# Routed expert stage: 24 of 39 token tiles processed in pairs of one expert, first layer computed transposed

### What does this kernel compute?

```python
x = x + tanh(g_xattn) * attention(layernorm(x), context)
xf = layernorm(x)                                     # 2048 x 256
# two shared experts, 256 -> 512 -> 256
sh = gelu(einsum('nd,sdh->snh', xf, sw1) + sb1)
shared_out = (einsum('snh,shd->nd', sh, sw2) + sb2.sum(0)) / 2
# eight routed experts, 256 -> 512 -> 256, two for each token
topv, topi = top_k(xf @ router_w + router_b, 2)
probs = softmax(topv)
comb = einsum('nke,nk->ne', one_hot(topi, 8), probs)
h = gelu(einsum('nd,edh->enh', xf, w1) + b1)
y = einsum('enh,ehd->end', h, w2) + b2
x = x + tanh(g_ffn) * (shared_out + einsum('ne,end->nd', comb, y))
```

### Which lines change?

The 39 slots become 6 single slots, 12 pairs (24 slots), and 9 single slots. The routing tables are built so that the two slots of a pair have the same expert. For a pair the rows of both slots are transposed side by side, the first layer's weights become the stationary operand and the 256 token columns the moving one, so the hidden layer comes out transposed in PSUM and GELU reads it there, in two halves; the back transposes of the hidden rows and the VectorE copy ahead of them are gone for these slots. The pair's first-layer weights (high and low, 512 KB each) are copied within SBUF by two DMAs into one of two fixed buffers ahead of each pair. These buffers lie where the low half of the shared experts' weights is, so that half (2 MB) is stored to DRAM before the routed stage and loaded back behind the last pair. The SyncE queue issues these copies between its table loads; GpSimd's order of gathers and scatters changes, with gathers up to three pairs ahead. Parts not shown widen other routing arrays and waits.

```diff
@@ -38,6 +38,10 @@
 TOPK = 2
 SLOT_TILES = TOK * TOPK // P + E - 1
 SLOTS = SLOT_TILES * P
+DOUBLES = (TOK * TOPK // P - E) // 2
+SINGLES = SLOT_TILES - 2 * DOUBLES
+DOUBLE0 = 6
+SINGLE1 = DOUBLE0 + 2 * DOUBLES
 SUB = 256
 TPS = SUB // P
...
@@ -123,6 +128,7 @@
 
         sw_raw = at_words("sw_raw", [P, 2 * SW_WORDS], AT_SW + 2 * SW_WORDS)
         sw_s = split("sw", [P, 2 * SW_WORDS], AT_SW, AT_SW + 2 * SW_WORDS)
+        w1_cur = at_words("w1_cur", [P, 2, 2, KD, HID], AT_SW + 2 * SW_WORDS, F32R)
         sw1_s = [v[:, 0:SW_WORDS].rearrange("p (s k n) -> p s k n", s=S, k=KD) for v in sw_s]
         sw2_s = [v[:, SW_WORDS:].rearrange("p (m n) -> p m n", m=SHC) for v in sw_s]
...
+            ("hr_hi", [P, 2, HC, P], F32R), ("hr_lo", [P, 2, HC, P], F32R), ("xsT2_lo", [P, KD, 2 * P], F32R)])
+
+        AT_HS, AT_HR = AT_STEP, AT_STEP + HID
+        AT_XST = AT_HR + HC * P + 2 * D
+        AT_HR_HI = AT_XST + 2 * KD * P + 2 * D
+        xsl2 = at_words("xsl2", [P, 2, D], AT_HS)
+        hr2 = at_words("hr2", [P, 2, 2 * P], AT_HR)
+        xsT2_hi = at_words("xsT2_hi", [P, KD, 2 * P], AT_XST, F32R)
+        hr2_hi = at_words("hr2_hi", [P, HC, 2 * P], AT_HR_HI, F32R)
+        hr2_lo = at_words("hr2_lo", [P, HC, 2 * P], AT_HR_HI + 2 * HC * P, F32R)
         PAIR_WORDS = 2 * SUB
...
-        assert (ROUTED1 - ROUTED0) % UNROLL == 0 and UNROLL % IN_FLIGHT == 0
+        assert DOUBLE0 % 2 == 0 and DOUBLES % 2 == 0 and 2 < DOUBLE0 < SINGLES
+
+        def entry(s):
+
+            return s if s < DOUBLE0 else s + SINGLES - DOUBLE0 if s < SINGLE1 else s - 2 * DOUBLES
+
+        def tile_of(d):
+
+            return 2 * d + DOUBLE0
+
+        def wide(d):
+
+            return 2 <= d < DOUBLES and d % 2 == 0
+
+        HS_TURNS = DOUBLE0
 
         def experts(eng):
 
             regs = [eng.alloc_register(f"expert{n}") for n in range(IN_FLIGHT)]
 
-            def fetch(s, u):
-
-                eng.load(regs[u % IN_FLIGHT], emap[0:1, at(s)])
-
-            return (lambda u: eng.snap(regs[u % IN_FLIGHT], min_val=0, max_val=E - 1)), fetch
-
-        def routed(eng, step, before={}):
-
-            for s in range(ROUTED0):
+            def fetch(n, q):
+
+                eng.load(regs[n % IN_FLIGHT], emap[0:1, at(q)])
+
+            return (lambda n: eng.snap(regs[n % IN_FLIGHT], min_val=0, max_val=E - 1)), fetch
+
+        def routed(eng, step, double, before={}):
+
+            for s in range(DOUBLE0):
                 if s in before:
                     before[s]()
-                step(s, s % 2, s)
-            with eng.Fori(0, (ROUTED1 - ROUTED0) // UNROLL) as j:
-                for u in range(UNROLL):
-                    step(j * UNROLL + (u + ROUTED0), (u + ROUTED0) % 2, u + ROUTED0)
-            for s in range(ROUTED1, SLOT_TILES):
-                step(s, s % 2, s)
+                step(s, s % 2)
+            double(0, 0, tile_of(0), 0)
+            with eng.Fori(0, DOUBLES // 2 - 1) as j:
+                for u in range(2):
+                    double(None, 1 - u, j * 4 + tile_of(1 + u), j)
+            double(DOUBLES - 1, 1, tile_of(DOUBLES - 1), DOUBLES // 2 - 1)
+            for s in range(SINGLE1, SLOT_TILES):
+                step(s, s % 2)
...
@@ -462,10 +493,24 @@
             for t in range(NT - 4, NT):
                 keep_y(t)
 
+            sp.wait_ge(sw_ready, SW_PIECES)
+            sp.dma_start(sw_lo_kept[:, :], sw_s[1][:, :].bitcast(F32)).then_inc(sw_kept, 16)
+
             sp.wait_ge(routed_all, 1)
             sp.wait_ge(pos_ready, TOPK * len(RANKED))
             sp.wait_ge(names_filled, 16)
             sp.dma_start(w2_raw[:, :, :, :], w2.rearrange("e (m p) n -> p e m n", p=P)).then_inc(ld_w2, 16)
+
+            double_expert = sp.alloc_register("double_expert")
+
+            def move_weights(d):
+
+                sp.load(double_expert, emap[0:1, entry(tile_of(d)):entry(tile_of(d)) + 1])
+                e = sp.snap(double_expert, min_val=0, max_val=E - 1)
+                for n in range(2):
+                    sp.dma_start(w1_cur[:, d % 2, n, :, :].bitcast(F32),
+                                 w1_s[n][:, at(e), :, :].rearrange("p a k n -> p (a k) n").bitcast(F32)
+                                 ).then_inc(w1_moved[d % 2], 16)
 
             sp.wait_ge(scattered, 16 * TOPK * NT)
             regs = [sp.alloc_register(f"names{n}") for n in range(IN_FLIGHT)]
@@ -473,10 +518,23 @@
                 n = s % IN_FLIGHT
                 if s >= IN_FLIGHT:
                     sp.wait_ge(xt_psum, s - IN_FLIGHT + 1)
-                sp.load(regs[n], name_tile[0:1, s:s + 1])
+                sp.load(regs[n], name_tile[0:1, entry(s):entry(s) + 1])
                 row = sp.snap(regs[n], min_val=0, max_val=NAME_TILES - 1)
                 sp.dma_start(table[:, s, :], name_tiles[at(row)].rearrange("a p c -> p (a c)")
                              ).then_inc(table_loaded[n], 16)
+                if s == DOUBLE0 - 1:
+                    sp.wait_ge(ht_psum, 1)
+                    sp.wait_ge(sw_kept, 16)
+                    sp.wait_ge(w1_ready, E)
+                    move_weights(0)
+                    move_weights(1)
+                d = (s - DOUBLE0) // 2
+                if 2 <= d < DOUBLES and s % 2 == 1:
+                    sp.wait_ge(h_psum, tile_of(d - 1))
+                    move_weights(d)
+                if s == SINGLE1 + 1:
+                    sp.wait_ge(h_psum, SINGLE1)
+                    sp.dma_start(sw_s[1][:, :].bitcast(F32), sw_lo_kept[:, :]).then_inc(sw_back, 16)
 
 
...
@@ -670,11 +729,20 @@
                 if s == 0:
                     pool.wait_ge(sh_lo, (EARLY - 1) * PAIRS + 1)
                     pool.wait_ge(first_pair_used, 1)
-                if s >= 2:
+                d = (s - DOUBLE0) // 2
+                if wide(d):
+                    if d == 2:
+                        pool.wait_ge(ht_psum, HS_TURNS)
+                    else:
+                        pool.wait_ge(xt_psum, s - 3)
+                elif 3 <= d < DOUBLES:
+                    pool.wait_ge(xt_psum, s - 3)
+                elif s >= 2:
                     pool.wait_ge(xt_psum, s - 1)
-                nc.gpsimd.indirect_dma_start(xsl[:, s % 2, :], None, y_rows,
+                into, loaded = (xsl2, xsl2_loaded) if wide(d) else (xsl, xsl_loaded)
+                nc.gpsimd.indirect_dma_start(into[:, s % 2, :], None, y_rows,
                                              bass.IndirectOffsetOnAxis(ap=table[:, s, 0:1].bitcast(I32), axis=0)
-                                             ).then_inc(xsl_loaded[s % 2], 16)
+                                             ).then_inc(loaded[s % 2], 16)
 
             def scatter(s):
 
@@ -686,11 +754,34 @@
                 pool.wait_ge(kept, 16 * NT // 2)
             gather(0)
             gather(1)
-            for s in range(SLOT_TILES):
+            for s in range(DOUBLE0):
+                gather(s + 2)
+                if s >= 3:
+                    scatter(s - 3)
+            gather(DOUBLE0 + 2)
+            gather(DOUBLE0 + 3)
+            scatter(DOUBLE0 - 3)
+            for n in range(2):
+                gather(tile_of(2) + n)
+            scatter(DOUBLE0 - 2)
+            for n in range(2):
+                gather(tile_of(3) + n)
+            scatter(DOUBLE0 - 1)
+            for d in range(1, DOUBLES):
+                if d + 3 < DOUBLES:
+                    for n in range(2):
+                        gather(tile_of(d + 3) + n)
+                if d == DOUBLES - 2:
+                    for n in range(2):
+                        gather(SINGLE1 + n)
+                if d == DOUBLES - 1:
+                    gather(SINGLE1 + 2)
+                for n in range(2):
+                    scatter(tile_of(d - 1) + n)
+            for s in range(SINGLE1 + 1, SLOT_TILES):
                 if s + 2 < SLOT_TILES:
                     gather(s + 2)
-                if s >= 3:
...
@@ -940,18 +1031,29 @@
                 nc.scalar.activation(ysl[:, par, :], bank[6 + par][:, 0:D], ACT.Identity,
                                      scale=table[:, at(s), 2:3].rearrange("p a c -> p (a c)")).then_inc(ye_ready, 1)
 
-            def step(s, par, u):
-                if not peeled(s) or s + 1 < SLOT_TILES:
+            def turned_wide(s, par):
+
+                act.wait_ge(xt_psum, s + 2)
+                nc.scalar.activation(xsT2_hi[:, :, :], bank[par][:, 0:2 * D].rearrange("p (k n) -> p k n", k=KD), ACT.Copy
+                                     ).then_inc(xt_hi, 2)
+
+            def step(s, par):
+                if s + 1 == DOUBLE0:
+                    turned_wide(s + 1, 0)
+                elif s + 1 < SLOT_TILES:
                     turned(s + 1, 1 - par)
                 else:
                     act.wait_ge(h_psum, SLOT_TILES)
                     columns(EARLY, late)
-                if not peeled(s) or s >= 2:
...
@@ -960,10 +1062,44 @@
                 act.wait_ge(ht_raw, s + 1)
```

(245 more changed lines are left out.)

33 lines of the change are left out of this document (11 added, 22 removed).

### What does the profiler show before the change?

The page is one execution under the profiler, slowest core; times in us unless marked ns, Lnnn a source line. Parts: engine busy times, 40 slices in busy tenths (PEclk is TensorE's granted clock), DMA queues, the critical chain, the costliest instruction groups (busy, mean ns, idle before and its releaser), DMA issues.

```text
span 386.8 us, 9113 instructions
## 1 busy us (share of the span) xinstructions
PE 380.0 (98%) x2734; PEld 354.9 (92%) x2735; DVE 279.1 (72%) x626; ACT 249.8 (65%) x601; POOL 221.6 (57%) x261
## 2 busy tenths in 40 slices
PE   8999999999999999999999999999999999999996
PEld 7898989999999899899999989999999999999996
DVE  4798898888988997797899895445544555445386
ACT  2776545646646626896878757766677666767850
POOL 8367675788788762577782335565555555562200
PEclk9999999999999999999999999999999999999999
DMA  7990000001000076003910122222222222231397
GB/s 232 314 311 2 2 27 15 16 23 32 14 14 27 17 258 218 16 2 120 283 39 1 30 48 77 82 70 75 77 82 68 82 68 82 70 79 43 86 355 254
DMA packets 32330, 35.89 MB, mean 93 GB/s; under 512 B 9514, under 2 KB 26348, under 8 KB 32300
## 3 DMA queue, kind: packets, MB, share of 16 engines
q1 hardware_dynamic: 27452, 25.20, 21.4%
q0 software_dynamic: 4768, 10.28, 8.8%
q10 hardware_dynamic: 80, 0.02, 0.0%
HBM read 25.79 MB, written 9.59 MB: 91 GB/s over the span
## 4 chain that ended last, share of the span: by engine, by line
PE 87%; ACT 4%; DMA 4%; DVE 3%; issue 1%; POOL 1%; DVEq 0%; ACTq 0%; POOLq 0%
PE psum L1338 14%; PE psum L1385 13%; PE psum L1112 11%; PE psum L1156 10%; PE psum L1219 10%; PE psum L1196 9%; PE psum L1404 4%; DMA y_rows<-ybuf 4%; PE psum L1079 3%; PE psum L1327 2%; PE psum L998 2%; PE psum L1036 2%; PE psum L1060 2%; ACT early_stage L857 1%; PE psum L1144 1%
## 5 line engine op out<-in xcount | busy, mean ns | idle before, releaser
L1869 DVE COPY hs<-psum 128x512 f32<-128x512 f32 x39 | 27.0, 691 | 56.2 <-PE psum L1385 56.2
L675 POOL DMA_INDIRECT xsl<-y_rows,table x39 | 38.4, 985 | 47.7 <-PE psum L1327 36.1
L682 POOL DMA_INDIRECT y_tok<-ysl,table x39 | 38.7, 992 | 31.7 <-ACT ysl L940 31.4
L957 ACT ACTIVATE hr<-psum,b_cur 128x128 f32<-128x128 f32 x156 | 44.4, 372 | 3.1 <-DVE hr_lo L1859 1.2
L656 POOL DMA_INDIRECT names<-named,pos x32 | 37.9, 1185 | 12.7 <-issue 7.9
L940 ACT ACTIVATE ysl<-psum,table 128x256 f32<-128x256 f32 x39 | 18.5, 475 | 38.5 <-PE psum L1338 38.5
L609 POOL TENSOR_TENSOR Eb<-Eb,rinv 128x512 f32<-128x512 f32 x32 | 33.5, 1067 | 12.0 <-DVE rinv L1590 12.0
L822 ACT ACTIVATE yTb<-psum 128x256 f32<-128x256 f32 x16 | 6.2, 385 | 42.9 <-PE psum L1176 42.9
L1338 PE MATMUL psum<-w_hi,hr_hi 128*128 x156 | 28.0, 301 | 0.0
L1859 DVE TENSOR_TENSOR hr_lo<-hr,hr_hi 128x512 fp32r<-128x512 f32 x39 | 26.6, 682 | 1.8 <-ACT hr_hi L961 1.8
L592 POOL TENSOR_TENSOR half_sum<-Eb 128x512 f32<-128x512 f32 x16 | 20.7, 1292 | 12.6 <-ACT Eb L777 12.4
(11 more groups left out here) (247 smaller groups left out, 1169.8 us busy)
## 6 DMA issues: line engine op xcount, KB each, us to landing
w_raw<-in_L_ffn_w SPq DMA_DIRECT2D x2, 4096.0 KB, 15.0
y_got<-y_tok SPq DMA_DIRECT2D x8, 512.0 KB, 7.5
xs_all<-in_x SPq DMA_DIRECT2D x4, 512.0 KB, 12.4
sw_raw<-in_L_ffn_sw SPq DMA_DIRECT2D x2, 1024.0 KB, 13.5
y_rows<-ybuf SPq DMA_DIRECT2D x16, 128.0 KB, 1.7
out<-xs_all SPq DMA_DIRECT2D x3, 512.0 KB, 3.0
wq_sb<-in_L_xattn_Wq SPq DMA_DIRECT2D x2, 512.0 KB, 7.3
wo_sb<-in_L_xattn_Wo SPq DMA_DIRECT2D x1, 1024.0 KB, 14.9
```

The lines of the kernel that those rows point to most:

```text
L675: nc.gpsimd.indirect_dma_start(xsl[:, s % 2, :], None, y_rows, bass.IndirectOffsetOnAxis(ap=table[:, s, 0:1].bitcast(I32), axis=0)).then_i ...
L682: nc.gpsimd.indirect_dma_start(y_tok, bass.IndirectOffsetOnAxis(ap=table[:, s, 1:2].bitcast(I32), axis=0), ysl[:, s % 2, :], None).then_in ...
L957: last = nc.scalar.activation(hr[:, m, :], bank[4 + par][:, m * P:(m + 1) * P], ACT.Gelu, bias=b1_cur[:, par, m:m + 1])
```

### How fast was the old version?

| | |
|---|---|
| Time, median of 3 runs | 387.73 us (387.66 to 387.75) |
| Profiled execution | 388.54 us, span in the trace 386.8 us |
| TensorE (PE) busy | 380.0 us, 98% |
| VectorE (DVE) busy | 279.1 us, 72% |
| ScalarE (ACT) busy | 249.8 us, 65% |
| GpSimd (POOL) busy | 221.6 us, 57% |
| Chain that ended last | PE 87%, ACT 4%, DMA 4%, DVE 3% |
| Granted TensorE clock | 1.0 of full speed |

### What did the forecast say?

TensorE was taken to set the routed stage's pace: 0.66 us saved a pair, 7.9 over 12 pairs and up to 10, less about 1 us for filling, routing and the switch, taken as 7.7: 380.0 us, range 375.5 to 388.0.

### Faster or slower?

The edit cost 1.4% of the run time.

The changed kernel takes 393.18 us, median of 6 runs (392.52 to 394.56), against 387.74 us for the kernel before (6 runs): a ratio of 1.0139, 95% interval 1.012 to 1.0159. It is 5.4 us slower; 380.0 was forecast, and the range ended at 388.0.

A forecast was written before the change was run, and what follows sets the result against it.

The forecast's parts named there:

- The gain on TensorE: Routed pairs: back transposes go (0.72 us), first layer adds 0.06; 0.66 a pair, 7.9 over 12 pairs, up to 10.
- ScalarE's loop has little slack but does not stall: Pairs: ScalarE's loop of 5.3 us plus some seven hand-overs, estimated 5.9, stays within the period of about 6.25.
- that fits barely: SyncE's queue in the pairs: weight copies, next table loads behind them, then gathers and scatters, still fit in the period.
- 3.8 and a latency: Weight copies of 1 MB a pair, sized from 4 MB in 15.0 us: 3.8 us plus latency.
- 6.25 forecast: New period of a pair in the routed stage, about 6.25 us against 6.96.
- that 1 us: Filling the first pair, the longer routing and the switch back to singles may cost about 1 us together.
- The strongest way that the forecast named for a loss: Pairs: copies take some 8 us or more, tables and scatters come late, each pair costs 7.6 us; slower had 0.18.
- its 396: Kernel time in us if each pair costs 7.6 instead of 6.96, which adds 8 us.

### Why was the prediction wrong?

**The cause.** The change made the kernel slower, 393.2 us against 387.7, because DMA traffic that it added delayed the scatters of the routed outputs in two places, about 5 us each. With the row tables loaded four pairs ahead instead of behind the weight copies, and only the waits for them changed beside that, the kernel took 388.3 us. Without the 2 MB load that brings the low half of the shared weights back (the last two shared sub-batches then use the high half in its place) it took 388.2. With both edits it took 384.1, about 1% less than the kernel before; as it leaves out a load that the computation needs, this shows what the two delays cost and is not a finished kernel.

**The gain on TensorE was there, and larger than forecast.** The forecast counted, for a pair (two slots of one expert), 0.72 us of back transposes gone and 0.06 more for the first layer, 0.66 in all, and up to 10 us over twelve pairs if longer runs of equal products start fewer times. In the kernel with early tables a pair takes 6.19 us (2.88 first layer, 0.36 transposes, 2.95 second layer) against 2 x 3.48 = 6.96: 0.77 us gained. Both layers took less than counted (2.96 and 3.02), the row transposes 0.10 more. In the kernel before, the first four products of a second layer took 0.56 us and the next four 0.47, so fewer starts of a run fit the gain, as the forecast allowed. Twelve pairs at that pace gain 9.2 us.

**"ScalarE's loop has little slack but does not stall" was right.** With the tables early, TensorE has no idle time in eight pairs in a row, each 6.19 us.

**The first step that failed: "that fits barely".** The forecast saw that table loads stand behind 1 MB of copies in SyncE's queue, and gathers and scatters behind the tables, and put this wait at nothing, without following it in time. The copies were somewhat longer than sized: the two of 512 KB for a pair, issued 0.6 us apart, landed in 3.4 and 4.6 us (medians), about 5.2 together, where 3.8 and a latency had been estimated. What was not followed is when the chain begins and who stands in it: SyncE issues a pair's copies only when a first layer has freed their buffer, and the next tables behind them; then, in GpSimd's order, a gather for a pair three steps ahead waits for its table, and the scatter that ScalarE needs now stands behind it. From 245 to 322 us SyncE waited 24.4 us for buffers, GpSimd 14.4 us for tables, ScalarE 8.9 us for scatters, and the mean period of ten pairs was 6.81 us instead of 6.25 forecast. The Trainium skill, "DMA: Bandwidth & Descriptors", section "Queues, rings and completion order", says that each DMA engine takes the descriptors of one ring in order. The trace fits that: a table's median landing was 1.6 us over 255 to 345 us before and 3.6 us over 245 to 320 us with copies in the same queue. That late tables cost the time, and not the bytes as such, is shown by two runs: with the tables early and all copies running eight pairs in a row took 6.19 us each, and with the 2 MB load gone as well, leaving out ten pairs' copies changed the time by 0.3 us, inside the intervals. Two things stay open. The early tables avoid both the late issue and the slow landing, so the share of each is not shown. And no run has late tables without the copies: in a pair of 7.57 us one scatter took 3.92 us, so the copies may have lengthened the delay that the tables began.

**The second step that failed: a term left out.** The forecast gave 1 us to the start, the longer routing and the switch back to single slots together, and did not price the 2 MB load of the shared weights, which is issued right behind the last pair's first layer. It landed in 8.5 us, and a scatter issued 0.6 us after it took 7.29 us (2.40 for the one in the chain at the same switch without the load). ScalarE's output waited for that scatter, and TensorE stood idle for 3.57 us. TensorE's granted clock behind that was 0.51, its 1.2 GHz level; the pair's second layer ran in 5.48 us, against 2.96 without the load, at the 2.4 GHz level. The Trainium skill, "TensorE: Matmul & The Clock Gate", Part 1, says that the clock is halved when the engine has not been busy and comes back with activity. The trace agrees: without the load the idle time was 0.86 us, and the clock stayed at 1.00. Early tables left this loss as it was (a scatter of 7.20 us, the two single slots behind the pairs 14.49 us), so it was the scatter beside the load and not the tables behind it. The load's share, idle time and clock together, was 5.1 us of the 14.28 that the two single slots took.

**The rest of that 1 us was too small as well.** With early tables and without the 2 MB load, the stretch from slot 5, the last single slot ahead of the pairs, to the start of the third single slot behind them gained 4.4 us instead of 9.2. The missing 4.8 lie at the ends: 2.3 in the two single slots behind the pairs (9.23 against 6.96), about half of it ahead of the last pair's second layer, where TensorE waits 0.87 us for ScalarE's outputs, and half in the next slot, which has no second layer to cover the VectorE copy and the transposes that hang on it; 1.0 in the slot ahead of the first pair (4.45 against 3.48); 0.5, 0.1 and 1.0 in the first three pairs (6.71, 6.28 and 7.16 against 6.19). Why each of these is as long was read from the trace alone and not tried; only of the third pair a run shows more: it falls to 6.46 us without its weight copies.

**The sum.** 7.7 us faster was forecast and 5.4 slower came, 13.1 apart. Twelve pairs at the forecast period of 6.25 are 75.0 us and took 81.1 (6.1); the two single slots behind them were 7.3 too long and the slot ahead of them 0.6; the 1 us that the forecast allowed for the ends is to be taken off. That makes 13.0. The strongest way that the forecast named for a loss, copies of 8 us or more for a pair, did not happen; its consequence, late tables and scatters, did, at about 5.2 us, and at a period of 6.81 and not the 7.6 that it gave. It did not name the 2 MB load, so its 396 lies near 393.2 partly by luck.

### What carries over to other kernels?

When a change adds bulk transfers, list every small transfer that follows them in the same queue and every in-order engine that waits for one of those: the stall appears where the engine's next instruction is needed, here a scatter behind a gather whose table was late. Small tables that are known early are best loaded well ahead of the bulk copies. A large load whose result is needed much later still takes bandwidth at once, so its start is a term of the sum, and an idle time that it causes on TensorE can cost again by the clock behind it.

### What did the runs show of the hardware that was not expected?

One MB of copies within SBUF for each pair left TensorE's pace untouched: with early tables, at 237 GB/s on average over 245 to 312 us, the 24 products of a pair's first layer took 2.88 us, and as much in the kernel without those copies. A scatter of 128 KB, issued from another queue just after a 2 MB load, took 7.29 and 7.20 us in two kernels, nearly as long as the load itself (8.5 and 8.4), against 2.40 for a scatter at the switch without it.
